# Norms, transposes and quantisation of a two-layer transformer by token tile, with FFN rows in two unequal parts

## The diff under test

Norm (`ln`, `lnF`), transposes (`tp`, `tpF`, `tpO`), the output projection (`wo`) and the quantisation of x (`xq`) become one step per 128-token tile. The hidden row of 704 is made in parts of 384 and 320 (24 and 20 blocks of 16); each part is scaled, rounded, transposed (`hT`) by itself, and the down product (`dn`) is made of two parts that add up in one bank. The product of the gate and up halves moves from GpSimd to VectorE, which reads the up half straight from PSUM, so ScalarE's copy of it is gone. The copies of q and k rows are made per group of 4 heads and hold q and k together: three per group of 64 partitions by 2 rows instead of six per two groups. The load of the first FFN weights waits until the first half of x is in, the affine vectors and the biases come in one DMA each, the last FFN's low parts of h1 are made by GpSimd, and the result is stored by tile. The order lists of all engines are new: TensorE's has 57 dummy products instead of 112, and the second side's first-layer FFN stands ahead of the second layer's first attention step.

```diff
+HALVES = ((0, 384), (384, 320))
 ORDERS = { "PE": """
...
-warm.12@0 tp.0@0 warm.14@1 qk.0.0@4 qk.0.1@1 warm.4@2 wt.0.0@6 ...
-pv.1.3.3 warm.1@2 out.1.3@0 dn.1.1@5 warm.14@2 tp.2@7 warm.5@2 qk.2.0@3 qk.2.1@6 warm.1@2 tpF.2@4 warm.5@2 u.2.0@4
+warm.12@0 tp.0.1@6 tp.0.0@4 warm.11@0 qk.0.0@6 qk.0.1@1 v.0@6 warm.2@0 tp.1.0@6 max.0.0.0@4 ...
+pv.1.3.3 tpF.1.1@2 out.1.3@7 wt.4.1@0 wt.5.0@4 u.1.2@5 wt.5.1@0 u.1.3@2 warm.1@1 hT.1.0@0 warm.5@1 dn.1.0@1 hT.1.1@5
+warm.6@7 tpF.2.0@2 warm.1@7 dn.1.1 warm.4@7 hT.1.2@3 u.2.0@0 u.2.1@5 dn.1.2@3 hT.1.3@2 tpF.2.1@4 tp.2.0@1 warm.2@7
...
     "DVE": """
-vpad.0 kpad.0.0 ln.0.0 kpad.0.1 ln.0.1 wq.0.0 tp.0 tp.0 w0.0 w0.1 wq.0.2 wq.1.0 qk.0.0 qk.0.1 ...
+kpad.0.0 kpad.0.1 ln.0.0.0 ln.0.1.0 vpad.0 ln.0.1.1 ln.0.0.1 w0.0 tp.0.0 tp.0.1 w0.1 tp.0.0 tp.0.1 ln.1.0.0 wq.0.0
...
-                    for part, done in ((0, "qk_hi"), (1, "qk_ready")):
-                        sp.wait_ge(*at(done, ("qk", i, c)))
-                        for n, pick in enumerate(PASSES):
-                            r = slice(n, KX, KX // HD)
-                            for which, dst in enumerate((q_rows[s][c][r, :, :], k_rows[c][r, :, s * HS:(s + 1) * HS])):
-                                if pick[which] == part:
-                                    sp.dma_start(dst.bitcast(F32), qk[c][:, 2 * which + part, :].bitcast(F32))\
-                                      .then_inc(sems[f"rows_in{c}"], 16)
+                    for n, (of_q, of_k) in enumerate(PASSES):
+                        sp.wait_ge(*at("qk_ready" if of_q or of_k else "qk_hi", ("qk", i, c)))
+                        dst = rows[c][n:KX:KX // HD, heads, :, s * HS:(s + 1) * HS].rearrange("d h w n -> d (h w) n")
+                        src = qk[c][g % 2 * GH * HD:(g % 2 + 1) * GH * HD, of_q:3 + of_k:2 + of_k - of_q, :]
+                        sp.dma_start(dst.bitcast(F32), src.bitcast(F32))\
+                          .then_inc(sems[f"rows_in{g}"], 16)
...
                 elif kind == "wload":
+                    if i == 0:
+                        sp.wait_ge(*at("x_loaded0", ("xload", 0)))
                     w_load(sp, i).then_inc(sems[f"w_first{i}"], 16)
...
-                elif kind == "u":
-                    t, w = step[2] // 2, step[2] % 2
-                    pool.wait_ge(*at("act_ready", step))
-                    pool.wait_ge(*at("hq_ready", ("hq", i - 1, t, 3)))
-                    pool.tensor_tensor(h_raw[t][:, w * HALF:(w + 1) * HALF], f_tanh[w], f_up[w], ALU.mult)\
-                        .then_inc(sems["h_ready"], 1)
...
                 elif kind == "hq" and step[3] == 1:
-                    t = step[2]
-                    pool.wait_ge(*at("qh1", ("hq", i, t, 0)))
-                    quant_divide(pool, t, h_raw[t]).then_inc(sems["qh2"], 1)
+                    n = step[2]
+                    pool.wait_ge(*at("qh1", ("hq", i, n, 0)))
+                    quant_divide(pool, 4 + n, h_part(h_raw, n)).then_inc(sems["qh2"], 1)
...
                 elif kind == "dn":
-                    pe.wait_ge(*at("hT_ready", ("hT", i, step[2], 1)))
-                    pe.wait_ge(*at("wt_lo", ("wt", NW - 1, 1)))
-                    n = 0
-                    for c in range(IC0):
+                    r = step[2] % 2
+                    pe.wait_ge(*at("hT_ready", ("hT", i, step[2])))
+                    pe.wait_ge(*at("wt_lo", ("wt", NW - 1, r)))
+                    n = 9 * r
+                    for c in range(3 * r, 3 * r + 3):
...
-            def stats(w, src, name, step, twice):
-                for t in range(T):
-                    dve.bn_stats(ln_st[w][:, t, :], src[:, t, :]).then_inc(sems[name], 1)
-                for t in range(T):
-                    dve.wait_ge(*at(name, step, t + 1))
-                    ins = dve.bn_aggr(ln_mv[w][:, t, :], ln_st[w][:, t, :])
-                ch.link(ins)
+            def moments(w, t, src, twice):
+                ch.link(dve.bn_stats(ln_st[w][:, t, :], src[:, t, :]))
+                ch.link(dve.bn_aggr(ln_mv[w][:, t, :], ln_st[w][:, t, :]))
                 scale, shift = (1 + EPS, EPS * EPS) if twice else (1.0, EPS)
-                dve.tensor_scalar(ln_ve[w][:, :], ln_mv[w][:, :, 1], scale, shift, ALU.mult, ALU.add)\
-                   .then_inc(sems[name.replace("stats", "moments")], 1)
+                return dve.tensor_scalar(ln_ve[w][:, t:t + 1], ln_mv[w][:, t, 1:2], scale, shift, ALU.mult, ALU.add)
...
                 elif kind == "u":
-                    w = step[2] % 2
+                    n, wide = step[2], HALVES[step[2] % 2][1]
+                    half = f_tanh[n % 2]
                     dve.wait_ge(*at("tanh_ready", step))
-                    stt(f_tanh[w], f_tanh[w], 1.0, ps[:, s, 0:HALF], ALU.add, ALU.mult).then_inc(sems["act_ready"], 1)
+                    ch.link(stt(half, half, 1.0, ps[:, s, 0:wide], ALU.add, ALU.mult))
+                    dve.wait_ge(*at("hq_ready", ("hq", i - 1, n, 3)))
+                    tt(h_part(h_raw, n), half, ps[:, s + 1, 0:wide], ALU.mult).then_inc(sems["h_ready"], 1)
...
+        def h_part(bufs, n):
+            first, wide = HALVES[n % 2]
+            return bufs[n // 2][:, first:first + wide]
```

More of the change, by code:

```diff
@@ L194 @@
-rows.3.1 negmax.3.0 negmax.3.1 negmax.3.2 negmax.3.3 store.3 store.4
+xload.0 wload.0 xload.1 wload.1 rows.0.0 rows.0.1 rows.0.2 rows.0.3 negmax.0.0 negmax.0.1 rows.1.0 rows.1.1
+negmax.0.2 rows.1.2 negmax.0.3 negmax.1.0 negmax.1.1 rows.1.3 negmax.1.2 negmax.1.3 rows.2.0 rows.2.1 negmax.2.0
+rows.2.2 rows.2.3 negmax.2.1 rows.3.0 negmax.2.2 rows.3.1 rows.3.2 negmax.2.3 rows.3.3 negmax.3.0 negmax.3.1
+negmax.3.2 negmax.3.3 store.3 store.4
 """,
@@ L255, in v_of, with h1_low @@
     return "v_ready" if att(i)[0] == 0 else "v_biased"
+def h1_low(i):
+    return "h1_last" if i == FFN[-1] else "h1_ready"
 def increments(step):
@@ L298, in increments @@
         "bsplit": {"b_hi": 1, "b_lo": 1},
-        "store": {"stored": 16},
+        "store": {"stored": 16 * T},
         "masks": {"masks_ready": 1},
@@ L362, in two_layers @@
     I1 = d["w_gu1"].shape[1] // 2
-    HALF = I0 // 2
     KQ = 3 * HD
     KX = P
-    assert S == 2 * HS and EC == 2 and 2 * HALF == I0 and HALF % BLK == 0 and NI0 * P == 2 * I0 and I1 == IC1 * P
+    assert S == 2 * HS and EC == 2 and sum(n for _, n in HALVES) == I0 and NI0 * P == 2 * I0 and I1 == IC1 * P
     pr = Program()
@@ L413, in two_layers @@
         rsum = sb("rsum", [P, T, GH])
-        q_scale = [sb(f"q_scale{i}", [P, 48]) for i in range(3)]
-        q_inv = [sb(f"q_inv{i}", [P, 48]) for i in range(3)]
-        q_amax = [sb(f"q_amax{i}", [P, 48]) for i in range(3)]
-        q_neg = [sb(f"q_neg{i}", [P, 48, 2]) for i in range(3)]
+        q_blocks = (48, 48, BLK, BLK, 24, 20, 24, 20)
+        q_scale, q_inv = ([sb(f"{name}{i}", [P, n]) for i, n in enumerate(q_blocks)] for name in ("q_scale", "q_inv"))
+        q_neg = [sb(f"q_neg{i}", [P, n, 2]) for i, n in enumerate(q_blocks)]
         xT = [sb(f"xT_{p}", [P, EC, HS], F32R) for p in "hl"]
@@ L424, in two_layers @@
         qk = [sb(f"qk{c}", [P, 4, HS], F32R) for c in range(2)]
-        q_rows = [[sb(f"q_rows{s}_{c}", [KX, 2 * GH, HS], F32R) for c in range(2)] for s in range(2)]
-        k_rows = [sb(f"k_rows{c}", [KX, 2 * GH, 2 * HS], F32R) for c in range(2)]
-        nm = [sb(f"nm{i}", [GH * T, P], F32R) for i in range(2)]
+        rows = [sb(f"rows{c}", [KX, 2 * GH, 2, 2 * HS], F32R) for c in range(2)]
+        q_rows = [[rows[c][:, :, 0, s * HS:(s + 1) * HS] for c in range(2)] for s in range(2)]
+        k_rows = [rows[c][:, :, 1, :] for c in range(2)]
+        nm = [sb(f"nm{i}", [GH, HS], F32R) for i in range(2)]
         negm = [sb(f"negm{i}", [P, GH * T]) for i in range(2)]
@@ L453, in two_layers @@
         hq, h_raw = [region("hq0"), region("hq1")], [region("h_raw0"), region("h_raw1")]
-        f_tanh, f_up = ([region(f"{name}{k}") for k in range(2)] for name in ("f_tanh", "f_up"))
+        f_tanh = [region(f"f_tanh{k}") for k in range(2)]
         wt_raw, q_exp = [region(f"raw{i}") for i in range(2)], region("q_exp")
@@ L543, in quant_scaled @@
             return eng.tensor_tensor(blocks(dst), blocks(xn), per_block(q_scale[w], xn.shape[-1] // BLK), ALU.mult)
-        x_flat = {s: xres[s].rearrange("p t e -> p (t e)") for s in range(2)}
         def w_load(eng, i):
@@ L683, in _ @@
                     s = att(i)[1]
-                    pool.wait_ge(prep_small, 48)
-                    pool.wait_ge(*at("xh_ready", ("ln", i, 1)))
+                    pool.wait_ge(prep_small, 16)
+                    for t in range(T):
+                        pool.wait_ge(*at("xh_ready", ("ln", i, t, 1)))
                     pool.tensor_tensor(xres[s], xres[s], b_o[:, :].unsqueeze(1).to_broadcast([P, T, E]),
@@ L744, in _ @@
                 if kind == "tp":
-                    for t in range(T):
-                        pe.wait_ge(*at("xh_ready", ("ln", i, 1), t + 1))
-                        for c in range(EC):
```

(95 more changed lines are left out.)

373 lines of the change are left out of this document (191 added, 182 removed).

## The computation

```python
def reference(x, ...):
    x = x + causal_attention(layernorm(x) -> layernorm * gamma + beta, w_qkv)        # 16 heads of 16
    x = x + fp4_ffn(layernorm(x), w_gate, w_up, w_down)                              # hidden 704
    x = x + window_attention(layernorm(x), Wq, bq, Wk, bk, Wv, bv, Wo, bo)           # window 64
    x = x + int8_ffn(layernorm(x), w_gate, w_up, w_down)                             # hidden 768

def fp4_quant_dequant(x):                      # blocks of 16 along the last dim, x and weights
    scale = max(max(abs(block)) / 6.0, 1e-12)
    idx = searchsorted([0.25, 0.75, 1.25, 1.75, 2.5, 3.5, 5.0], abs(block / scale))
    return GRID[idx] * sign(block) * scale     # GRID = 0, 0.5, 1, 1.5, 2, 3, 4, 6

def fp4_ffn(x, w_gate, w_up, w_down):
    fp4_linear = lambda x, w: quant(x) @ quant(w).T
    h = silu(fp4_linear(x, w_gate)) * fp4_linear(x, w_up)
    return fp4_linear(h, w_down)
```

## Where the time went without the edit

| | before |
|---|---|
| median of 3 runs | 220.22 us (218.78 to 228.43) |
| profiled execution: time / span of its slowest core | 219.16 us / 217.4 us |
| spans of the 8 cores | 212.3 to 217.4 us |
| TensorE busy | 190.3 us (88%) in 1526 products |
| VectorE busy | 157.9 us (73%) in 294 instructions |
| ScalarE busy | 96.4 us (44%) in 180 |
| GpSimd busy | 86.7 us (40%) in 109 |
| chain that ended last, by engine | PE 47%, DVE 16%, issue 9%, DMA 9%, POOL 7%, ACT 6%, SPq 3% |

### One profiled run, no edit

How to read it: one execution, slowest core, us unless ns; L and a number is a source line. 1 busy time by engine, 2 the same in 40 slices (tenths; PEclk the granted TensorE clock), 3 DMA queues, 4 the chain that set the end, 5 groups by cost and what they waited for, 6 DMA issues and landing times.

```text
span 217.4 us, 4153 instructions; the slowest of 8 cores (212.3 to 217.4 us)
## 1 busy us (share of the span) xinstructions
PE 190.3 (88%) x1526; PEld 148.5 (68%) x1526; DVE 157.9 (73%) x294; ACT 96.4 (44%) x180; POOL 86.7 (40%) x109
## 2 busy tenths in 40 slices
PE   5659789399998999898999799889698899999993
PEld 2228566387565698466666597788586799898682
DVE  6888687737899799987477439986735865478483
ACT  2033957088845646477302241323551255562350
POOL 7155565863893837955332134630700010001000
PEclk9988999879999999999999999999999999999999
DMA  6701737605350003400000460000437200000101
GB/s 174 210 3 47 212 107 120 174 10 141 104 160 18 0 3 106 184 4 0 0 3 2 115 179 1 1 0 4 87 85 203 64 5 1 4 0 5 48 2 48
DMA packets 12388, 14.30 MB, mean 66 GB/s; under 512 B 1616, under 2 KB 11344, under 8 KB 12368
## 3 DMA queue, kind: packets, MB, share of 16 engines
q1 hardware_dynamic: 9056, 8.20, 13.5%
q10 hardware_dynamic: 2256, 3.48, 6.4%
q0 software_dynamic: 1056, 2.36, 3.7%
HBM read 7.15 MB, written 0.52 MB: 35 GB/s over the span
## 4 chain that ended last, share of the span: by engine, by line
PE 47%; DVE 16%; issue 9%; DMA 9%; POOL 7%; ACT 6%; SPq 3%; ACTq 1%; POOLq 0%
PE ps L915 5%; PE ps L865 4%; DMA q_rows<-nm 4%; PE ps L832 4%; PE ps L796 4%; PE ps L764 4%; PE ps L957 4%; DVE negm L1223 3%; ACT work L1046 3%; SPq L579 3%; POOL work L543 3%; PE ps L844 2%; DMA q_rows<-qk 2%; DMA work<-in_x 2%; PE ps L943 2%
## 5 line engine op out<-in xcount | busy, mean ns | idle before, releaser
L1223 DVE TENSOR_REDUCE negm<-ps 128x4 f32<-128x768 f32 (+4 forms) x40 | 38.9, 1001 | 7.8 <-PE ps L799 5.4
L1046 ACT ACTIVATE work<-ps 128x1024 f32<-128x1024 f32 (+3 forms) x40 | 32.4, 832 | 24.4 <-PE ps L836 8.7
L728 PE MATMUL ps<-identb 128*128 128x512 bf16 x112 | 30.8, 407 | 2.2 <-POOLq L608 2.2
L612 POOL TENSOR_TENSOR ln_rs<-ln_ve,neg_half 128x2 f32<-128x2 f32 x8 | 5.8, 723 | 53.5 <-DVE ln_ve L1135 53.5
L543 POOL TENSOR_TENSOR work<-work,q_scale 128x768 f32<-128x768 f32 (+2 forms) x12 | 16.2, 1351 | 26.4 <-DVE work L540 26.4
L832 PE MATMUL ps<-q_rows,k_rows 128*128 128x256 f32 (+1 forms) x96 | 16.8, 310 | 5.3 <-DMA q_rows<-nm 4.4
L980 ACT ACTIVATE work<-ps 128x256 f32<-128x256 f32 (+3 forms) x38 | 16.5, 436 | 10.2 <-PE ps L865 6.4
L796 PE MATMUL ps<-k_rows,q_rows 127*128 127x128 f32 (+3 forms) x64 | 17.9, 382 | 2.4 <-DMA q_rows<-qk 1.3
L728 PEld LDWEIGHTS ps<-identb 128*128 128x128 bf16 x112 | 10.8, 103 | 13.2 <-issue 3.2
L832 PEld LDWEIGHTS ps<-q_rows,k_rows 128*128 128x128 f32 x96 | 14.1, 201 | 7.1 <-issue 4.5
L865 PE MATMUL ps<-work 128*32 128x256 f32 (+3 forms) x352 | 17.7, 322 | 0.0
(11 more groups left out here) (142 smaller groups left out, 498.2 us busy)
## 6 DMA issues: line engine op xcount, KB each, us to landing
q_rows<-qk SPq DMA_DIRECT2D x24, 128.0 KB, 2.5
k_rows<-qk SPq DMA_DIRECT2D x24, 128.0 KB, 2.5
w_first<-in_w_gu POOLq DMA_DIRECT2D x1, 1536.0 KB, 8.2
work<-in_w_att ACTq DMA_DIRECT2D x2, 512.0 KB, 6.1
work<-in_w_qkv ACTq DMA_DIRECT2D x2, 384.0 KB, 5.6
work<-in_w_gu SPq DMA_DIRECT2D x2, 384.0 KB, 8.5
w_gu_h<-in_w_dn POOLq DMA_DIRECT2D x1, 768.0 KB, 5.6
work<-in_w_dn ACTq DMA_DIRECT2D x2, 352.0 KB, 3.4
```

The lines of the kernel that those rows point to most:

```text
L728: pe.matmul(ps[:, bank, :], identb[:, :], repeated(identb, 4), start=True, stop=True, skip_group_check=True)
L1046: act.activation(dst, head_columns(s, n, heads)[:, :, skip:n], ACT.Exp, scale=HD ** -0.5)\
L1223: dve.tensor_reduce(dst, src, AX_X, ALU.max, negate=True).then_inc(sems["max_done"], 1)
```

## Timing with the edit

New time over old: 0.9583, so faster.

The changed kernel takes 210.34 us (median of 4 runs, 209.97 to 211.31) where the kernel before, in the same comparison, takes 220.09 us: a ratio of 0.9583, with an interval from 0.9525 to 0.964. The profiled execution took 210.33 us, with a span of 208.2 us on its slowest core (202.5 to 208.2 us).

What follows compares the result with a forecast made beforehand. Chains passing from engine to engine were taken to bound the stages, not TensorE. Savings of 4 (head), 1 (second layer), 5 to 6 (parts, norms) and 1 (tail), against VectorE's 2 to 3, gave about 9 us: 210.5 us, range 204 to 217.

Steps and rivals of the forecast that it cites:

- row copies 1 us at the head and 1 in the second layer: Copies of q and k rows: three per head group instead of six save 1 us of issues at the head, another 1 later.
- parts 5 (6 with the tiled norms): From 110 to 154 us: parts of 384 and 320 let transposes and half the down products start earlier, saving 5 us.
- the gain of 1 us in the second layer: Second layer's copies of q and k rows: claimed to give another 1 us.
- The head: 4 us predicted: First 25 us: earlier x, memsets and weight work behind the norm, and fewer copies together save 4 us.
- About 2 us off the load: First 25 us, where the chain waits 4.89 us for x: loading x ahead of the FFN weights helps save about 2 us.
- the memsets, which were to stand behind VectorE's norm: Head, VectorE's queue: memsets and weight work moved behind the norm take 1 to 2 us off.
- 1 off the issues: Head, issues of the q and k copies, 0.59 us each: three per head group instead of six save 1 us.
- VectorE's 2 to 3 us against it: VectorE: eight products taken from GpSimd at about 0.5 us, and splits repeating fixed parts of small instructions, cost 2 to 3 us.
- the strongest way to 221 us: VectorE, with more, smaller steps in rigid order, limits 40 to 150 us and gives back 10 us; slower overall had chance 0.05.
- booked as a cost to VectorE: Eight products, 0.94 us each on GpSimd, cost VectorE about 0.5 us each, within the 2 to 3 us counted against.
- The tail: 1 us predicted: End of the kernel: storing by tile and making low parts on GpSimd gives 1 us.
- 15 us of filler: TensorE's list: 57 dummies instead of 112 agrees with shorter gaps; the 55 fewer are 15 us by the row's mean.

## Afterwards

### Why the prediction came out, and the step of it that was wrong

**The cause.** The gain of 9.75 us (220.09 to 210.34) comes from the finer pieces and the new order together. In the changed kernel, putting back the six row copies per 8 heads makes 219.94 us, and quantising the hidden row whole makes 219.56: either one eats the gain. Both together make 228.19, so the new order (with norms by tile and the product on VectorE) is by itself about 10 us slower than the old one (ratio 1.0456). Under the old order the finer copies alone make 219.52 us, which is no gain, and the parts of 384 and 320 alone make 223.64, a loss of 5 us; the two together were not run there. The new order interleaves the two sides of the first layer and sets the second side's FFN ahead of the second layer's attention. With both pieces coarse in it, TensorE of the slowest core waits 11.8 us for q and k rows and 8.3 us for the quantised hidden rows; with both fine, 5.6 us for rows, and no such wait for hidden rows stands among its largest. VectorE's idle time in the FFN stages of the first layer falls from 19.6 us of 90 in the kernel before to 5.4 us of 82.

**The total and the range held**: 210.5 us was predicted, within 204 to 217, and 210.34 came. That the total came so close is luck, as the terms of the sum were not what the runs measured.

**The step that failed** is the way the terms were sized and added: row copies 1 us at the head and 1 in the second layer, parts 5 (6 with the tiled norms), each as a saving on the chain of the old order. Measured in the new order, the copies are worth 9.6 us (219.94 to 210.34) and the parts 9.2 (219.56 to 210.34). The order itself, which had no term, costs 10 (ratio 1.0456). By the ratios, +4.6 -4.4 -4.4 points make -4.2. Under the old order itself the copies gave nothing and the parts lost 5 us, so the sum fits neither order: a cost that it left out and two savings that it made too small left about the same difference. Against the kernel before, the gain of 1 us in the second layer did not show either: from the end of the second FFN step to the last attention output the changed kernel takes 44.7 us, and the kernel before 42.8.

**The head: 4 us predicted, 3.8 measured** at the first row maxima (25.9 to 22.1 us, median of the cores), on partly other grounds. "About 2 us off the load" of x was 1.1: x did land sooner (the weight load that waits for it was issued at 3.71 us on the slowest core), but the memsets, which were to stand behind VectorE's norm, did not: one held the norm to 5.11 us, and a second of 1.76 us held the normalisation to 8.68, where it had begun at 9.8 before at the median core. The larger part came behind that, where the low parts of the first weights are split earlier: the first low parts of q and k start at 15.8 us instead of 20.8. With the head's order put back on top of the six copies the kernel takes 222.3 us, against 219.94 with the copies alone, so the order of the head may carry some 2 us to the end, but the intervals of the two overlap. "1 off the issues" is 0.7 us at the first maxima.

**VectorE's 2 to 3 us against it**: its work rose by 11.4 us (157.9 to 169.3), and its share of the chain from 16% to 35%. It did become the busiest engine of the middle stages, which was the strongest way to 221 us, and the time fell nevertheless, because the added work went into its idle time. The move of the product from GpSimd was booked as a cost to VectorE. It is a gain: with the product back on GpSimd, and ScalarE's copy of the up half with it, the kernel takes 214.33 us, 4 us more. GpSimd needs 1.08 us for 384 columns where VectorE needs 0.55, on the way to the quantisation.

**The tail: 1 us predicted, 1.4 measured** from the last attention output to the last VectorE instruction; no run tested its parts by themselves.

**The dummies**: 55 fewer were taken as 15 us of filler, which is the busy time for each (30.8 us for 112, or 0.275) and not the row's mean of 407 ns. Their busy time fell by 11.6 us (30.8 to 19.2), as each of the 57 left has 0.34.

**What stays open.** The norms, transposes and the quantisation of x by tile were not undone by themselves, so their share of the order's price or worth is not known. Nor was the old order run with both finer pieces, or an order drawn up anew for coarse ones: the 10 us are those of the new lists with their pieces merged, and these lists hold 55 fewer dummies. How much of each 9 to 10 us is waiting and how much is the lower clock that came with the waits (0.90 instead of 0.97 from 100 to 150 us with whole hidden rows) is not separated.

### What to carry to other kernels

When each engine runs a fixed list, granularity and order are one change: a finer piece under the old list may give nothing or cost time, and a new order over coarse pieces may cost as much as the pair gains, so neither should be thrown out on a test of it alone. The idle time of the engine that will be fullest in the stage bounds what such a change can give there, as long as that engine's work does not shrink; here it was 19.6 us of 90, of which added work took 6.2 and the gain of the stage 8. Adding what each piece would save on the present chain gave terms that no run bore out. Before taking credit for an earlier load, look in the timeline, and on more than one core, at what the engine that uses it does at that moment: here the load was in by 3.71 us on one core, and memsets held the norm to 5.11.

### What the runs showed of the hardware that was not expected

**VectorE's small steps stretch beside GpSimd.** In the kernel before with only its hidden rows split, the same VectorE instruction took 0.35 us for 384 columns with GpSimd idle and 0.99 us for 320 columns when a GpSimd step of 0.84 us started 0.02 us earlier; over the four of each, the means are 549 and 997 ns. A step on 20 columns took 814 ns and one on 24 columns 339. VectorE's busy time rose by 7.5 us (157.9 to 165.4) from that split, in 24 more instructions; by the stretched steps, a part of what reads as busy is waiting. The Trainium skill, page "SBUF — State Buffer", section "Who interferes with whom", states that VectorE and GpSimd share a pair of ports as an exclusive lock, that `tensor_scalar` is among the operations that can take it, and that whichever issues first keeps it for its whole instruction; the trace agrees, as the 0.99 us step ended 0.17 us after the GpSimd step that had started ahead of it (136.66 against 136.49 us).

**The granted clock differed from core to core.** In the changed kernel, from 36 to 46 us, the slowest core ran at a mean of 0.68 and another at 1.00, with the same program:

```profile
36.00:46.00 10.00, 6.82 (x32) 4.52 (x30) 6.24 (x10) 4.40 (x8) 5.19 (x8) 0.68 0.63 141
```

```profile
36.00:46.00 10.00, 7.93 (x66) 5.51 (x67) 7.99 (x13) 6.50 (x12) 4.14 (x5) 1.00 0.49 118
```

The first core's TensorE had waited 2.86 us for its row copies there, the second's 1.89 us; the next score product took 0.66 us on the first and 0.41 on the second. Over the eight cores the clock does not simply follow this wait: cores that waited 2.9, 2.5 and 2.2 us had 0.68, 0.83 and 0.83, but one that waited 1.6 us had 0.83 and one that waited 0.2 us had 0.91, where waits of 0.8, 1.2 and 1.9 us went with 1.00. The spans of the two cores are 208.2 and 202.5 us. They were 1.4 us apart at the first row maxima (22.3 and 20.9 us) and 5.1 us apart at the second attention output (52.6 and 47.5 us), so most of the difference arose between the two; how it divides between wait and clock is not shown. The metric is that of the slowest core, and a view of one core does not show such a spread.
